# Down products of the feed-forward split into high and low parts, in a rewritten tail order with four chunk buffers

### What does this kernel compute?

```python
x = y + attn(layernorm(y))          # q, k, v, softmax, Wo, biases
xt = layernorm(x)
shared = einsum('tse,she->th', gelu(xt @ shared_up), shared_down)
probs = softmax(xt @ router_w.T)
gate = probs where among the top 4, else 0
routed = einsum('tre,rhe->th', gelu(xt @ routed_up) * gate[:, :, None], routed_down)
out = x + shared + routed
```

### What was edited?

The down product of a chunk is split into `down_hi` (two products that need the chunk's high part alone) and `down_lo` (the one that needs `a_lo`). The buffers `a32` and `a_lo` go from three to four (`HELD`), and the waits that free them follow. The order of TensorE's calls in the tail is rewritten; ScalarE makes gelu 3 ahead of `o_hi` of the last unit; VectorE makes `activate(1)` ahead of `o_lo` of the last unit, `activate(2)` ahead of the last `add_wo`, `activate(3)` ahead of the statistics of x1, `ln_lo(3)` ahead of `activate(6)` and `route_diff(1)` ahead of `activate(7)`. Every product, multiply and subtraction is still made once.

```diff
@@ -87,6 +87,7 @@
     BIAS_WITH = 5
     EARLY = 4
     RING = 6
+    HELD = 4
     DVE_LO = (15, 17)
     assert D == P and N == 512 and HALF == 4 and NE == 16 and B == 2 and len(order) == NW
 
@@ -143,9 +144,9 @@
         oT_lo = sb("oT_lo", [P, 2, N], BF16)
         sel = sb("sel", [P, RC, P], BF16)
         warm = sb("warm", [P, N], BF16)
-        a_lo = sb("a_lo", [P, 3, N], BF16)
+        a_lo = sb("a_lo", [P, HELD, N], BF16)
         gl = sb("gl", [P, RING, N], F32)
-        a32 = sb("a32", [P, 3, N], F32)
+        a32 = sb("a32", [P, HELD, N], F32)
         o_st = sb("o_st", [P, B, N], F32)
 
         ps_s = pb("ps_s", [P, 2, N])
@@ -200,7 +201,7 @@
             return p32[:, h, kc, :].bitcast(BF16).rearrange("p (n two) -> p n two", two=2)[:, :, 1]
 
         def act_tile(k):
-            return gl[:, k % RING, :] if k % CH == 0 else a32[:, k % 3, :]
+            return gl[:, k % RING, :] if k % CH == 0 else a32[:, k % HELD, :]
 
         def wo_bank(x):
             return ps_m[:, x == X - 2, :]
@@ -339,9 +340,9 @@
 
             def chunk_lo(k):
                 pool.wait_ge(*act_ready(k))
-                if k >= 3:
-                    pool.wait_ge(S["down"], k - 2)
-                nc.gpsimd.tensor_tensor(a_lo[:, k % 3, :], act_tile(k), act_hi(k), ALU.subtract).then_inc(S["al_ok"], 1)
+                if k >= HELD:
+                    pool.wait_ge(S["down"], k - HELD + 1)
+                nc.gpsimd.tensor_tensor(a_lo[:, k % HELD, :], act_tile(k), act_hi(k), ALU.subtract).then_inc(S["al_ok"], 1)
 
             for k in range(3):
                 chunk_lo(k)
@@ -480,10 +481,10 @@
                     act.wait_ge(S["down"], k - RING + 1)
                 act.activation(gl[:, k % RING, :], up_bank(k), ACT.Gelu).then_inc(S["gelu"], 1)
 
-            for k in range(3):
+            for k in range(4):
                 gelu(k)
             o_hi(X - 1)
-            for k in range(3, 8):
+            for k in range(4, 8):
                 gelu(k)
             xT_hi(3)
             gelu(8)
@@ -728,13 +729,13 @@
                 i = b * RC + c - 1
                 dve.wait_ge(S["gelu"], k + 1)
                 dve.wait_ge(S["gbc"], i + 1)
-                if k >= 3:
-                    dve.wait_ge(S["down"], k - 2)
-                nc.vector.tensor_tensor(a32[:, k % 3, :], gl[:, k % RING, :], ps_o[:, i % 2, :], ALU.mult).then_inc(S["act_ok"], 1)
+                if k >= HELD:
+                    dve.wait_ge(S["down"], k - HELD + 1)
+                nc.vector.tensor_tensor(a32[:, k % HELD, :], gl[:, k % RING, :], ps_o[:, i % 2, :], ALU.mult).then_inc(S["act_ok"], 1)
 
             def chunk_lo(k):
                 dve.wait_ge(*act_ready(k))
-                nc.vector.tensor_tensor(a_lo[:, k % 3, :], act_tile(k), act_hi(k), ALU.subtract).then_inc(S["al_dve"], 1)
+                nc.vector.tensor_tensor(a_lo[:, k % HELD, :], act_tile(k), act_hi(k), ALU.subtract).then_inc(S["al_dve"], 1)
 
             def result(b):
                 dve.wait_ge(S["down"], (b + 1) * CH)
@@ -751,21 +752,21 @@
                     nc.vector.tensor_scalar(xn[:, t, :], turned[:, t, :], ln[:, 0, t:t + 1], ln[:, 2, t:t + 1],
                                             ALU.subtract, ALU.mult).then_inc(S["xn_dve"], 1)
 
+            activate(1)
             o_lo(LAST)
-            activate(1)
+            activate(2)
             add_wo(LAST)
-            activate(2)
+            activate(3)
             dve.wait_ge(S["x1_turned"], 2)
             for part in range(3):
                 ln_stats(3, turned, part)
-            activate(3)
             activate(4)
             norm_x1()
             activate(5)
+            ln_lo(3)
             activate(6)
-            ln_lo(3)
+            route_diff(1)
             activate(7)
-            route_diff(1)
             for part in range(5):
                 route_gates(1, part)
             activate(8)
@@ -1090,70 +1091,93 @@
                 n = sum(j < k for j in DVE_LO)
                 return (S["al_dve"], n + 1) if k in DVE_LO else (S["al_ok"], k + 1 - n)
 
-            def down(k):
+            def down_hi(k):
                 b, c = divmod(k, CH)
                 wd, d = AT[("d", c)], ps_z[:, b, :]
                 pe.wait_ge(*act_ready(k))
-                three(d, w_hi[:, wd, :], w_lo[:, wd, :], act_hi(k), a_lo[:, k % 3, :],
-                      lo_ready(k), c == 0, c == CH - 1).then_inc(S["down"], 1)
+                mm(d, w_hi[:, wd, :], act_hi(k), start=c == 0, stop=False)
+                mm(d, w_lo[:, wd, :], act_hi(k), start=False, stop=False)
+
+            def down_lo(k):
+                b, c = divmod(k, CH)
+                pe.wait_ge(*lo_ready(k))
+                mm(ps_z[:, b, :], w_hi[:, AT[("d", c)], :], a_lo[:, k % HELD, :], start=False, stop=c == CH - 1).then_inc(S["down"], 1)
+
+            def down(k):
+                down_hi(k)
+                down_lo(k)
 
             pv_chunk(8 * LAST + 4)
             pv_chunk(8 * LAST + 5)
             up(2)
             pv_chunk(8 * LAST + 6)
             pv_chunk(8 * LAST + 7)
+            down_hi(0)
             up(3)
             pe.wait_ge(S["o_ok"], X)
             pe.wait_ge(S["acc_ok"], sums(LAST - 1))
             turn_o(LAST)
             pe.wait_ge(S["gTl_ok"], 1)
             spread_gates(1)
+            up(4)
             spread_gates(2)
-            up(4)
+            up(5)
             out_proj(LAST)
-            down(0)
-            up(5)
             spread_gates(3)
+            up(6)
             turn_x1(1)
+            down_lo(0)
+            spread_gates(4)
             down(1)
-            up(6)
-            spread_gates(4)
-            down(2)
             up(7)
+            down_hi(2)
+            up(8)
             spread_gates(5)
-            down(3)
             spread_gates(6)
+            down_lo(2)
+            down_hi(3)
             turn_ln(3)
-            up(8)
+            down_lo(3)
             down(4)
             spread_gates(7)
+            down_hi(5)
             route(1)
-            down(5)
+            down_lo(5)
             up(9)
+            down_hi(6)
+            up(10)
+            down_hi(7)
             spread_gates(8)
-            down(6)
-            up(10)
+            down_lo(6)
+            down_lo(7)
+            up(11)
             turn_gates(1)
-            up(11)
-            down(7)
             up(12)
-            down(8)
+            down_hi(8)
+            down_hi(9)
+            down_lo(8)
             pe.wait_ge(S["gTl_ok"], 2)
             spread_gates(10)
             spread_gates(11)
-            down(9)
             up(13)
+            down_lo(9)
+            down_hi(10)
+            spread_gates(12)
             up(14)
-            down(10)
-            spread_gates(12)
-            for k in range(11, 14):
-                up(k + 4)
-                down(k)
-                spread_gates(k + 2)
+            down_lo(10)
+            up(15)
+            spread_gates(13)
+            spread_gates(14)
+            up(16)
+            down(11)
+            spread_gates(15)
+            up(17)
+            down(12)
+            spread_gates(16)
+            down(13)
+            spread_gates(17)
             for k in range(14, K_ALL):
                 down(k)
-                if k + 2 < K_ALL:
-                    spread_gates(k + 2)
 
 
 def build_program(nc, shapes):
```

### What did one profiled run look like?

How to read it: one execution, slowest core, us unless ns; L and a number is a source line. 1 busy time by engine, 2 the same in 40 slices (tenths; PEclk the granted TensorE clock), 3 DMA queues, 4 the chain that set the end, 5 groups by cost and what they waited for, 6 DMA issues and landing times.

```text
span 226.5 us, 6372 instructions; the slowest of 8 cores (225.9 to 226.5 us)
## 1 busy us (share of the span) xinstructions
PE 216.2 (95%) x2631; PEld 120.6 (53%) x2631; DVE 181.0 (80%) x299; ACT 139.7 (62%) x249; POOL 176.2 (78%) x176
## 2 busy tenths in 40 slices
PE   7899899999999999999999999999998999999993
PEld 2334456555665655655656555655655657444430
DVE  3598789997988888888979997988898626697464
ACT  2788876559775767576747566865554557438330
POOL 1199899998988898889899996787678774375551
PEclk9999999999999999999999999999999999999998
DMA  6991000000000000000000000000000000000011
GB/s 130 263 315 63 0 3 6 1 3 0 3 3 0 3 3 0 3 1 3 3 0 3 3 1 3 0 3 4 0 3 3 0 3 3 0 0 1 4 46 46
DMA packets 4109, 5.28 MB, mean 23 GB/s; under 512 B 624, under 2 KB 2288, under 8 KB 4080
## 3 DMA queue, kind: packets, MB, share of 16 engines
q1 hardware_dynamic: 3808, 4.74, 7.1%
q10 hardware_dynamic: 272, 0.13, 0.2%
HBM read 4.35 MB, written 0.52 MB: 22 GB/s over the span
## 4 chain that ended last, share of the span: by engine, by line
PE 65%; DVE 18%; ACT 6%; issue 6%; DMA 2%; POOL 1%; POOLq 0%; DVEq 0%; ACTq 0%
PE ps_s L872 17%; DVE mx L599 6%; PE ps_o L864 5%; PE ps_o L865 5%; PE ps_o L866 5%; PE ps_z L838 4%; PE ps_m L798 4%; PE ps_m L799 3%; PE ps_m L802 3%; PE ps_s L880 3%; PE ps_m L906 3%; ACT p L444 3%; DVE o_sb L610 2%; DMA y_tok<-y 2%; PE ps_m L829 1%
## 5 line engine op out<-in xcount | busy, mean ns | idle before, releaser
L329 POOL TENSOR_TENSOR p_lo<-p 128x512 bf16<-128x512 f32 x126 | 133.4, 1085 | 20.6 <-ACT p L444 20.6
L444 ACT ACTIVATE p<-ps_s 128x512 f32<-128x512 f32 x128 | 69.7, 595 | 51.8 <-PE ps_s L872 28.2
L599 DVE TENSOR_REDUCE mx<-ps_z 128x2 bf16<-128x1024 f32 x60 | 73.2, 1219 | 9.7 <-PE ps_z L838 9.5
L864 PE MATMUL ps_o<-vt,p 128*128 128x65 bf16 x512 | 56.3, 193 | 0.8 <-DVE o_sb L610 0.4
L864 PEld LDWEIGHTS ps_o<-vt,p 128*128 128x128 bf16 x512 | 47.6, 97 | 17.0 <-issue 5.6
L865 PE MATMUL ps_o<-vt,p 128*128 128x64 bf16 x512 | 56.2, 195 | 0.0
L866 PE MATMUL ps_o<-vt,p_lo 128*128 128x65 bf16 x512 | 55.9, 192 | 0.0
L865 PEld LDWEIGHTS ps_o<-vt,p 128*128 128x128 bf16 x512 | 47.7, 97 | 5.7
L866 PEld LDWEIGHTS ps_o<-vt,p_lo 128*128 128x128 bf16 x512 | 47.8, 99 | 0.0
L872 PE MATMUL ps_s<-q_hi,kt 64*128 64x512 bf16 x128 | 25.0, 387 | 2.2 <-ACT p L444 1.5
L872 PE MATMUL ps_s<-q_lo,kt 64*128 64x512 bf16 x128 | 24.3, 376 | 0.0
(11 more groups left out here) (162 smaller groups left out, 371.8 us busy)
## 6 DMA issues: line engine op xcount, KB each, us to landing
w<-w SPq DMA_DIRECT2D x12, 256.0 KB, 7.8
x1T<-yT SPq DMA_DIRECT2D x1, 512.0 KB, 7.6
outT<-o_st SPq DMA_DIRECT2D x4, 128.0 KB, 1.8
y_tok<-y SPq DMA_DIRECT2D x1, 256.0 KB, 8.6
y_tok<-y ACTq DMA_DIRECT2D x1, 128.0 KB, 2.3
y_tok<-y SPq DMA_DIRECT2D x1, 128.0 KB, 3.6
w<-w SPq DMA_DIRECT2D x1, 128.0 KB, 9.0
b_col<-b_cols SPq DMA_DIRECT2D x1, 12.5 KB, 5.5
```

What stands on the lines that cost most here:

```text
L329: nc.gpsimd.tensor_tensor(p_lo[:, h, kc, :], p32[:, h, kc, :], p_hi(h, kc), ALU.subtract).then_inc(S["plo_ok"], 1)
L444: act.activation(p32[:, h, kc, :], ps_s[:, s % 2, :], ACT.Exp, scale=SCALE).then_inc(S["exp_ok"], 1)
L599: nc.vector.tensor_reduce(mx[:, x % 2, :, t], max_banks(x, t)[:, :, :], AX.X, ALU.max).then_inc(S["max_ok"], 1)
L864: mm(d, ph, vh, start=(kc == 0 and t == 0), stop=False, skip_group_check=True)
```

### How fast was the old version?

| | us |
|---|---|
| Time before, median of 3 (228.20 to 228.64) | 228.36 |
| The profiled execution, its own time | 228.29 |
| Its span, slowest core (all cores 225.9 to 226.5) | 226.5 |
| TensorE busy (PE) | 216.2 (95%) |
| VectorE busy (DVE) | 181.0 (80%) |
| GpSimd busy (POOL) | 176.2 (78%) |
| ScalarE busy (ACT) | 139.7 (62%) |
| TensorE busy in the stretch 193 to 222 us | 27.80 of 29.00 |
| Start of the last TensorE product | 223.00 |

### Faster or slower?

The edit saved 1.0% of the run time.

The kernel takes 225.91 us (median of 4 runs, 225.66 to 226.52) where the kernel before, on the same chip, takes 228.50. The ratio is 0.9896, interval 0.9879 to 0.9913: 1.0% faster, about 2.4 us (2.0 to 2.8); the two medians stand 2.6 us apart, inside that interval. The profiled execution took 225.73 us and its slowest core has a span of 223.9 us, 2.6 less than before. All cores show a granted clock of 0.998 to 1.000, so no core lost time to the clock.

The account below looks back on a forecast made before the run. The prediction took TensorE to bound the last 35 us, so only its idle time could be gained: 2.7 us of gaps less 0.45 us of new waits gives 2.25 us off 228.36, so 226.1 us, from 225.4 to 227.0.

Parts of the forecast that it names:

- TensorE bounds the tail and only its idle time can be gained: Last 35 us: TensorE is the bound, no product is added or removed, so only its idle time can be gained.
- two high products of chunk 0 fill the gap ahead of the turn of the last unit's output: Ahead of the turn of the last head pair: down_hi(0), two products or 0.45 us, stands in the 0.54 us gap.
- the low product of chunk 3 gets slack: Gap of 0.36 us before chunk 3's low product: its low half gets a turn and four more positions of slack.
- the 0.48 us in front of the turn of the gates goes: Before the turn of the gates: a gap counted at about 0.4 us, among the idle time to be gained.
- the end gains nearly all of 1.2 us because the spreads stand further ahead: Chunks 14 to 17: spreads issued ahead of chunk 14, four buffers, ten products queued; nearly all of 1.2 us back.
- TensorE reaches the turn of the normalised x1 early and waits about 0.3 us, and 0.15 us at route: New waits set against the gain, at the turn of the normalised x1 and at route: 0.45 us subtracted.
- the four larger and four smaller gaps: TensorE's idle gaps in the last 35 us, four larger and four smaller, together 2.7 us to be gained.
- the low gates of the second sequence come just in time: Last step of the second sequence's routing chain: ends near 209.9, TensorE comes near 210.1, no wait but little slack.
- The way to the other side: Multiplies before oT_lo and statistics each delay routing 0.68 us; TensorE waits before chunk 10's spread: 228.9 us; slower 0.03.

### Why was the prediction right?

The prediction was 226.1 us, from 225.4 to 227.0, and the kernel took 225.91. It gave "faster" a chance of 0.93; the kernel is faster clear of noise, by 1.0%. The main cause is the one it named: TensorE had idle time in the tail of the kernel before, and the new order of its products, with the split of the down products and the fourth buffer that this order needs, filled it. By the starts of TensorE's products eight gaps of before (0.54, 0.21, 0.36, 0.48, 0.15, 0.25, 0.15 and 0.66 us) come to 2.80 us; after, some 0.25 us of such idle time is left, and the last product starts 2.62 us earlier, at 220.38 us instead of 223.00. Sizes below are taken from the traces, as the stretch from the start of the turn of the last unit's output (TensorE's transposes of it, at 193.55 us) to the start of TensorE's last product: 29.44 us before, 26.83 after, the same within 0.02 us on all eight cores. The time fell by 2.4 us (2.0 to 2.8).

Point by point:

- **That TensorE bounds the tail and only its idle time can be gained**: shown. The same number of products runs, in the four windows of 6 us from 193 to 217 us TensorE is busy 6.00 of 6.00 in each, where before it was 5.57, 5.81, 5.68 and 6.00.
- **That two high products of chunk 0 fill the gap ahead of the turn of the last unit's output**: shown. The gap went from 0.54 to 0.08 us with the turn at the same instant, and with the down products not split it was 0.54 again. Without the split the stretch was 0.75 us longer, 0.45 of it the two products that were then made behind the turn.
- **That the low product of chunk 3 gets slack**: shown by the rows. GpSimd delivers the low part near 201.7 us, before near 201.8, but TensorE asks for it at 202.28 instead of 201.49, so the 0.36 us are gone. The prediction put a turn and four more products in front of it; counted from the turn of the last unit's output it is a turn and two more. The split is not needed for this: without it no gap came here either.
- **That the 0.48 us in front of the turn of the gates goes** (put at 0.4): it went, but the prediction said only "earlier turns" of what fills it. The turn of the normalised x1 starts at 201.80 us instead of 202.28, the last routing step of VectorE ends at 207.32 instead of 207.89, and TensorE asks for its result at 207.88 instead of 207.46. With the old orders of VectorE and ScalarE, without the split and with three buffers alike no gap came there, which leaves TensorE's order as what closed it.
- **That the end gains nearly all of 1.2 us because the spreads stand further ahead**: shown. With the old order put back from chunk 9's low product on, and all else kept, four gaps of together 1.21 us were back and the stretch was 1.24 us longer. Twelve products stand behind the last spread, not ten as the prediction had it. About 0.3 us of the largest of these gaps, the 0.66 us before the low product of chunk 16, is VectorE making the low part of chunk 15 ahead of the multiply of chunk 16 (an estimate: there the multiply started 0.77 us after the start of its spread, 218.91 against 218.14, and in the kernel after a multiply starts 0.48 after it where VectorE is free); an order that moves this step alone was not tried.
- **"TensorE reaches the turn of the normalised x1 early and waits about 0.3 us, and 0.15 us at route"**: this is the term that was mis-sized. Measured were 0.04 us at the turn of the normalised x1 (its four parts in 0.48 us instead of 0.44), nothing new at route (0.04 idle before and after), and 0.13 at the turn of x1 (0.08 in front of it, 0.05 in it), which the prediction did not have. With the 0.08 us left in front of the first turn that is 0.25 us, not the 0.45 of the sum; the four larger and four smaller gaps, put at 2.7, were 2.8. That is why the forecast of 2.25 us fell short of the 2.6 in the trace. The two errors, 0.2 and 0.1 us, are smaller than what the timed runs can tell (2.4 us, from 2.0 to 2.8), so that the time came within 0.2 us of the forecast is in part luck.
- **That the low gates of the second sequence come just in time**: the low parts of the gates, on which the spread of chunk 10 waits, were forecast near 209.9 against a request near 210.1, and measured at 209.87 against 210.08. The slack of 0.2 us is all there is: with the down products not split the gates came 0.44 us later, counted from the turn of the last unit's output (16.76 us after it against 16.32), and TensorE stood still for 0.30 us.
- **The way to the other side, multiplies put ahead of routing steps delaying that chain by 0.68 us each, 228.9 us**: it did not come, as both multiplies fell into time in which VectorE had been idle (1.47 us in front of oT_lo, the low part of the last unit's output, and 0.66 us in front of the statistics of x1). oT_lo starts at 195.13, 0.15 us later than before, and the statistics at 198.06, 0.12 us earlier. VectorE's timeline in the kernel before:

```profile
194.98 0.75 DVE L620 SCALAR_TENSOR_TENSOR oT_lo<-ps_m,b_col,oT_hi 128x512 bf16<-128x512 f32 x1 [1.47 <-ACT oT_hi L385]
...
198.18 0.89 DVE L513 BATCH_NORM_STATS2 stats<-ps_m 128x6 f32<-128x128 f32 x4 [0.66 <-PE ps_m L923]
```

Nor does the price of this way follow from its own terms: with the low gates at 211.3 instead of 209.9, TensorE would have stood still for about 1.2 us in front of the spread of chunk 10, and 226.1 + 1.2 is 227.3 us, not 228.9. But the mechanism is real, and the fourth buffer is what keeps it away: with three buffers under the new order, the multiply of chunk 3 waited for the down product of chunk 0, the statistics started 5.43 us after the turn of the last unit's output instead of 4.51, and TensorE lost about 0.9 us at the turn of the normalised x1 and the two spreads ahead of it.

The prediction spoke of the buffers only at the end of the tail. That was too little: with three buffers the stretch was 1.52 us longer, 0.9 of it at the front. And four buffers in the old order gave nothing (228.24 us against 228.21, ratio 1.0002, from 0.9992 to 1.0011). So the parts are not terms that add up: taken away one by one from the kernel after, the fourth buffer costs 1.52 us, the order of the end 1.24, the split 0.75, and the order of ScalarE and VectorE 0.41, together 3.9 us of a gain of 2.6. By the ratios of the timed runs they cost 1.3, 0.9, 0.5 and 0.4 us of 2.4; the last two stand within the noise of those runs, and only the traces show them. Which share of the front's gain belongs to TensorE's order alone was not tried by itself.

The spacing of TensorE's products is what makes such gaps readable. In this trace products of 512 columns with a contiguous moving operand start every 0.216 us on the mean (71 of them in the tail of the kernel after, as those at 213.99, 214.20, 214.42 and 214.63). The Trainium skill, page "TensorE: Matmul & The Clock Gate", section "Step-by-step: what each phase is for", gives 216 ns for this, and the trace agrees. The trace also agrees with the Trainium skill, page "PSUM — Partial Sum Buffer", section "Engine vs sequencer instructions", by which matrix products start and complete in program order: in the kernel before, the low product of chunk 3 waited from 201.49 to 201.84 and no product behind it went ahead.

### What carries over to other kernels?

When an engine is 95% busy and the rest is many small waits, list the gaps by the starts of its instructions, find for each the chain that feeds it, and put between the chain's start and its use as many independent products as the chain is long; splitting a product into the part that needs the late operand and the part that does not gives more pieces to place. A buffer is worth what the order makes of it: count it in the order in which it will run, at every place where that order puts a producer early, and not only where the ring was seen to be tight.

### What did the runs show of the hardware?

The moving operand's layout shows in TensorE's spacing: a product of 512 columns whose moving operand is every second bf16 of a float32 tile (the high parts of chunks, L1098 and L1099) is followed after 0.227 us on the mean of 35 in the tail (as 219.93, 220.16, 220.38 in the profile after), against 0.216 us on the mean of 71 for contiguous ones, in the same trace. The low products of the chunks, which add into the same bank with the same weights but read a contiguous operand, are among the latter. Over the 36 high products of the down stage this is some 0.4 us, an estimate from these two spacings (36 x 0.011); no run tried a contiguous high part.
